# Scan stage: half fills and half scans, 16 decay buffers, TensorE's program without a loop, rounding on ScalarE

**Trace summary.** One profiled execution on the slowest core, in us unless ns is written; L12 is line 12 of the kernel. 1 busy time (PEld: TensorE's weight loads), 2 busy tenths in 40 slices (PEclk: granted clock), 3 DMA queues, 4 the chain that ended last, 5 costly groups with the idle time before them and its releaser, 6 DMA issues. The chain is left out here.

```text
span 4871.4 us, 94527 instructions
## 1 busy us (share of the span) xinstructions
PE 3803.1 (78%) x34074; PEld 2313.6 (47%) x34106; DVE 3052.3 (63%) x4044; ACT 2380.3 (49%) x3586; POOL 2384.8 (49%) x2053
## 2 busy tenths in 40 slices
PE   5898888788888788788368777777777777786797
PEld 3566222244444222355246555555555555565232
DVE  3434666577777677565657666667666667676332
ACT  2332545466666344335345555555555555553354
POOL 7511000155555111235658777777777777786100
PEclk9998999899999899889778888888888888887899
DMA  3000000000000000000145555555555555553001
GB/s 78 16 1 10 23 0 0 5 2 2 2 2 2 1 0 0 0 0 1 41 148 186 170 169 173 166 168 173 168 167 178 170 177 169 177 178 122 0 0 35
DMA packets 174751, 374.79 MB, mean 77 GB/s; under 512 B 95708, under 2 KB 104296, under 8 KB 141288
## 3 DMA queue, kind: packets, MB, share of 16 engines
q1 hardware_dynamic: 170344, 365.94, 24.5%
q0 software_dynamic: 4096, 4.20, 0.5%
HBM read 355.32 MB, written 14.75 MB: 76 GB/s over the span
## 5 line engine op out<-in xcount | busy, mean ns | idle before, releaser
L2353 DVE TENSOR_TENSOR_SCAN G_state<-G_decays,G_drive_ps 128x512 f32<-128x512 f32 x1024 | 1178.5, 1203 | 570.2 <-PE G_drive_ps L2630 342.6
L2407 POOL TENSOR_TENSOR G_state<-G_state,G_c_wide 128x512 f32<-128x512 f32 x1024 | 1282.2, 1276 | 484.5 <-DVE G_state L2353 427.8
L2630 PE MATMUL G_drive_ps<-G_diag,G_duT 32*128 32x128 f32 x8192 | 364.1, 319 | 440.5 <-DVE G_state L2353 329.6
L2646 PE MATMUL G_y_ps<-ident,G_state 128*128 128x128 f32 x4096 | 618.1, 299 | 0.9 <-POOL G_state L2407 0.9
L2646 PEld LDWEIGHTS G_y_ps<-ident,G_state 128*128 128x128 f32 x4096 | 515.9, 155 | 145.2 <-issue 102.3
L2630 PEld LDWEIGHTS G_drive_ps<-G_diag,G_duT 32*128 32x128 f32 x8192 | 303.9, 215 | 501.0 <-DVE G_state L2353 349.4
L2488 ACT ACTIVATE G_decays<-G_dt,G_af 128x508 f32<-128x508 f32 x512 | 337.7, 709 | 1.6 <-DVE G_state L2353 1.2
L2488 ACT ACTIVATE G_decays<-G_dt,G_ab 128x508 f32<-128x508 f32 x512 | 332.1, 710 | 0.7
L1226 POOL TENSOR_TENSOR C_e<-C_e 128x512 f32<-128x512 f32 x128 | 162.4, 1269 | 263.0 <-ACT C_e L1286 263.0
L869 DVE TENSOR_TENSOR L0m_hid<-L0m_hid,L0m_cw_ps 128x1024 f32<-128x1024 f32 x128 | 156.2, 1220 | 138.1 <-PE L0m_cw_ps L1008 109.2
L1365 PE MATMUL C_eT_ps<-ident,C_e 128*128 128x128 f32 x1024 | 167.3, 286 | 74.4 <-ACT C_eT L1292 74.4
(11 more groups left out here) (440 smaller groups left out, 7778.2 us busy)
## 6 DMA issues: line engine op xcount, KB each, us to landing
G_c_wide<-G_c_rows SPq DMA_DIRECT2D x256, 1024.0 KB, 5.2
G_diag<-G_blocks SPq DMA_DIRECT2D x256, 256.0 KB, 5.8
h<-in_positions_dram SPq DMA_DIRECT2D x1, 4096.0 KB, 12.9
G_xn_rows<-G_xn_chunk SPq DMA_DIRECT2D x8, 512.0 KB, 2.6
G_xn<-G_xn_rows SPq DMA_DIRECT2D x32, 128.0 KB, 3.9
G_c_rows<-G_low SPq DMA_DIRECT2D x256, 8.0 KB, 3.8
out_dram<-h SPq DMA_DIRECT2D x1, 4096.0 KB
G_blocks<-G_state SPq DMA_DIRECT2D x2, 1056.0 KB
```

What stands on the lines that cost most here:

```text
L2353: nc.vector.tensor_tensor_scan(state[:, slot % RING, :], decays[:, slot % DEEP, :, :].rearrange("p g t -> p (g t)"), fed, 0.0, ALU.mult, A ...
L2407: nc.gpsimd.tensor_tensor(here, here, c_wide[:, slot // QUAD % 2, slot % QUAD, :], ALU.mult).then_inc(weighted, 1)
L2630: ins = nc.tensor.matmul(drive_ps[:, g, b * P:(b + 1) * P].rearrange("p (j s) -> p j s", s=QUAD), duT[rows, k, b, :], diag[rows, k, b, :, ...
L2646: ins = nc.tensor.matmul(y_ps[:, k, g * P:(g + 1) * P], state[:, slot % RING, g * P:(g + 1) * P], ident[:, :], start=False, stop=(s == NST ...
```

**Starting point.**

- time, median of 3 runs: 4871.29 us (4862.24 to 4876.28)
- profiled execution, its own time: 4873.19 us
- span of its trace: 4871.4 us
- busy share of the span: TensorE, VectorE, ScalarE, GpSimd: 78%, 63%, 49%, 49%
- mean granted TensorE clock: 0.89 of full speed
- scans on VectorE, whole kernel: 1024 of 1203 ns mean, 1178.5 us busy, 570.2 us idle ahead of them
- weighing on GpSimd, whole kernel: 1024 of 1276 ns mean, 1282.2 us busy, 484.5 us idle ahead
- fills on TensorE, whole kernel: 8192 matmuls, 364.1 us busy, 440.5 us idle ahead

**Computes.**

```python
def _mamba(x, in_w, conv_w, conv_b, xproj_w, dt_w, dt_b, A_log, D_param, out_w):
    ...
    xz = x @ in_w.T
    xin, z = jnp.split(xz, 2, axis=-1)
    ...
    xc = jax.nn.silu(conv.swapaxes(1, 2) + conv_b)
    x_dbl = xc @ xproj_w.T
    dt_low = x_dbl[..., :DT_RANK]
    Bm = x_dbl[..., DT_RANK:DT_RANK + D_STATE]
    Cm = x_dbl[..., DT_RANK + D_STATE:]
    dt = jax.nn.softplus(dt_low @ dt_w.T + dt_b)
    A = -jnp.exp(A_log)

    def step(h, inps):
        dt_t, B_t, C_t, u_t = inps
        dA = jnp.exp(dt_t[:, :, None] * A)
        h = dA * h + dt_t[:, :, None] * B_t[:, None, :] * u_t[:, :, None]
        y = jnp.einsum('bdn,bn->bd', h, C_t)
        return (h, y)
    ...
    y = ys.swapaxes(0, 1) + D_param * xc
    y = y * jax.nn.silu(z)
    return y @ out_w.T
```

**Modification.** The drive of a quad (four slots) is filled in two halves, of sequences 0, 1 and 2, 3 of the tile (`side` 0 and 1, 256 columns each), and each slot is scanned in two instructions of 256 columns: for each quad first the four scans of side 0, then the four of side 1. The fill of a side waits for the four scans of that side in the quad before. There are 16 decay buffers in place of 8, and ScalarE makes the decays eight slots ahead of the scans (the last eight slots of a tile make the first eight decays of the next). TensorE adds up a state eight slots back in place of six, and its program for the stage is written out for all 34 passes in place of the loop; the other engines keep theirs. In the softplus, the rounding of `1 + mag` goes from one VectorE instruction to two of ScalarE, and the subtraction after it from GpSimd to VectorE, so that GpSimd has two instructions a tile fewer. Some lines that rename semaphores are left out.

```diff
@@ -2143,9 +2143,11 @@
     h, ident = S["h"], S["ident"]
     SLOTS = 2 * NST
     RING = 16
-    DEEP = 8
+    DEEP = 16
     QUADS = SLOTS // QUAD
-    LAG = 6
+    LAG = 8
+    SPAN = COLS // 2
+    AHEAD = 8
     per_slot = [n for q in range(QUADS) for n in ((1, 1, 1, 2) if q in (2, 3, 4, 5) else (0, 1, 1, 1))]
     due = [list(range(sum(per_slot[:j]), sum(per_slot[:j + 1]))) for j in range(SLOTS)]
...
@@ -2268,7 +2270,7 @@
                 def spread_blocks(n, k):
 
                     sp.wait_ge(blocks_written, 16 * G * (n + 1))
-                    wait_reuse(sp, filled, QUADS // 2 * (n * 2 + k - 1))
+                    wait_reuse(sp, filled, QUADS * (n * 2 + k - 1))
...
-                def round_off(k, n):
-
-                    wait_reuse(dve, dt_ready, n * 2 + k - 1)
-                    nc.vector.tensor_scalar(rounded[:, k, :], mag[:, k, :], 1.0, 1.0, ALU.add, ALU.subtract).then_inc(rounded_ready, 1)
+                def remainder(k, n):
+
+                    kk = n * 2 + k
+                    dve.wait_ge(rounded_ready, kk + 1)
+                    dve.wait_ge(clip_ready, kk + 1)
+                    nc.vector.tensor_tensor(clip[:, k, :], clip[:, k, :], rounded[:, k, :], ALU.subtract).then_inc(rest_ready, 1)
...
-                def scan(slot, n):
-
-                    m = n * SLOTS + slot
-                    if slot % QUAD == 0:
-                        dve.wait_ge(filled, n * QUADS + slot // QUAD + 1)
-                    dve.wait_ge(decay_ready, m + 1)
-                    wait_reuse(dve, summed, m - RING + 1)
-                    fed = drive_ps[:, :, :].rearrange("p g (t s) -> p (g t) s", s=QUAD)[:, :, slot % QUAD]
-                    nc.vector.tensor_tensor_scan(state[:, slot % RING, :], decays[:, slot % DEEP, :, :].rearrange("p g t -> p (g t)"), fed,
+                def scan(slot, side, n):
+
+                    quad, i, m = slot // QUAD, slot % QUAD, n * SLOTS + slot
+                    if i == 0:
+                        dve.wait_ge(filled, (n * QUADS + quad) * 2 + side + 1)
+                    if side == 0:
+                        dve.wait_ge(decay_ready, m + 1)
+                        wait_reuse(dve, summed, m - RING + 1)
+                    here = slice(side * SPAN, (side + 1) * SPAN)
+                    fed = drive_ps[:, :, :].rearrange("p g (t s) -> p (g t) s", s=QUAD)[:, here, i]
+                    nc.vector.tensor_tensor_scan(state[:, slot % RING, here], decays[:, slot % DEEP, :, :].rearrange("p g t -> p (g t)")[:, here], fed,
                                                  0.0, ALU.mult, ALU.add).then_inc(scanned, 1)
...
@@ -2360,7 +2366,7 @@
                             silu_u(j // 4, f, 1 - p)
                         if j in (8, 12):
                             clipped(j // 12, f)
-                            round_off(j // 12, f)
+                            remainder(j // 12, f)
...
@@ -2372,24 +2378,19 @@
                             silu_z(1, n)
                         if j == 24:
                             gate(0, n)
-                        scan(j, n)
+                        for i in range(2):
+                            scan(j // QUAD * QUAD + j % 2 * 2 + i, j % QUAD // 2, n)
...
             def _(pool):
-                def remainder(k, n):
-                    kk = n * 2 + k
-                    pool.wait_ge(clip_ready, kk + 1)
-                    pool.wait_ge(rounded_ready, kk + 1)
-                    nc.gpsimd.tensor_tensor(rounded[:, k, :], clip[:, k, :], rounded[:, k, :], ALU.subtract).then_inc(dt_chain, 1)
-
                 def time_step(k, n, p):
                     kk = n * 2 + k
-                    pool.wait_ge(dt_chain, kk + 1)
+                    pool.wait_ge(rest_ready, kk + 1)
                     pool.wait_ge(ln_ready, kk + 1)
                     wait_reuse(pool, decay_ready, (kk - (1 if k == 0 else 3)) * NST)
-                    nc.gpsimd.tensor_tensor(dt[:, k * (1 + p), :], mag[:, k, :], rounded[:, k, :], ALU.add).then_inc(dt_ready, 1)
+                    nc.gpsimd.tensor_tensor(dt[:, k * (1 + p), :], mag[:, k, :], clip[:, k, :], ALU.add).then_inc(dt_ready, 1)
...
@@ -2402,15 +2403,13 @@
                     m = n * SLOTS + slot
                     if slot % QUAD == 0:
                         pool.wait_ge(c_in[slot // QUAD % 2], 16 * (n * (SLOTS // QUAD // 2) + slot // (2 * QUAD) + 1))
-                    pool.wait_ge(scanned, m + 1)
+                    pool.wait_ge(scanned, (n * QUADS + slot // QUAD) * 2 * QUAD + QUAD + slot % QUAD + 1)
                     here = state[:, slot % RING, :]
                     nc.gpsimd.tensor_tensor(here, here, c_wide[:, slot // QUAD % 2, slot % QUAD, :], ALU.mult).then_inc(weighted, 1)
...
@@ -2461,17 +2460,21 @@
                     nc.scalar.activation(mag[:, k, :], (ring1 if k else ring0)[:, :], ACT.Abs).then_inc(mag_ready, 1)
                     act.wait_ge(mag_ready, kk + 1)
                     nc.scalar.activation(mag[:, k, :], mag[:, k, :], ACT.Exp, scale=-1.0).then_inc(exp_ready, 1)
+                    act.wait_ge(exp_ready, kk + 1)
+                    wait_reuse(act, rest_ready, kk - 1)
+                    nc.scalar.activation(rounded[:, k, :], mag[:, k, :], ACT.Copy, bias=1.0).then_inc(plus_ready, 1)
+                    act.wait_ge(plus_ready, kk + 1)
+                    nc.scalar.activation(rounded[:, k, :], rounded[:, k, :], ACT.Copy, bias=-1.0).then_inc(rounded_ready, 1)
 
                 def logarithms(n):
                     for k in range(2):
                         act.wait_ge(clip_ready, n * 2 + k + 1)
-                        act.wait_ge(rounded_ready, n * 2 + k + 1)
                         nc.scalar.activation(mag[:, k, :], mag[:, k, :], ACT.Ln, bias=1.0).then_inc(ln_ready, 1)
...
@@ -2484,7 +2487,7 @@
                     k, s = slot // NST, slot % NST
                     if s == 0:
                         act.wait_ge(dt_ready, n * 2 + k + 1)
-                    wait_reuse(act, scanned, n * SLOTS + slot - DEEP + 1)
+                    wait_reuse(act, scanned, n * (2 * SLOTS) + (slot - DEEP) // QUAD * (2 * QUAD) + QUAD + slot % QUAD + 1)
                     nc.scalar.activation(decays[:, slot % DEEP, :, 1:], dt[:, k * (1 + p), :].rearrange("p (g t) -> p g t", g=G)[:, :, 1:],
                                          ACT.Exp, scale=S["G_a" + DIRS[k]][:, s:s + 1]).then_inc(decay_ready, 1)
 
@@ -2493,8 +2496,9 @@
                     if j == 0 and isinstance(n, int) and n == -1:
                         spread(0, 0)
                         tanh_u(0, 0)
-                    if exists(n):
-                        decay(j, n, p)
+                    tile, side = (n, p) if j + AHEAD < SLOTS else (f, 1 - p)
+                    if exists(tile):
+                        decay((j + AHEAD) % SLOTS, tile, side)
...
-                def fill(quad, n):
+                def fill(quad, side, n):
 
                     k, part = quad // (QUADS // 2), quad % (QUADS // 2)
-                    if part == 0:
+                    if part == 0 and side == 0:
                         pe.wait_ge(duT_ready, n * 2 + k + 1)
                         pe.wait_ge(diag_in[k], 16 * G * (n + 1))
-                    wait_reuse(pe, scanned, n * SLOTS + quad * QUAD)
+                    wait_reuse(pe, scanned, n * (2 * SLOTS) + (quad - 1) * 2 * QUAD + QUAD * (side + 1))
                     for b in range(BLKS):
-                        for g in range(G):
+                        for g in (2 * side, 2 * side + 1):
                             rows = slice(g * BLK, (g + 1) * BLK)
                             ins = nc.tensor.matmul(drive_ps[:, g, b * P:(b + 1) * P].rearrange("p (j s) -> p j s", s=QUAD), duT[rows, k, b, :],
                                                    diag[rows, k, b, :, part * QUAD:(part + 1) * QUAD], start=True, stop=True)
...
                     if j % QUAD == 0 and exists(n):
-                        fill(j // QUAD, n)
+                        fill(j // QUAD, 1, n)
+                    if j % QUAD == 2:
+                        tile, quad = (n, j // QUAD + 1) if j < SLOTS - QUAD else (f, 0)
+                        if exists(tile):
+                            fill(quad, 0, tile)
...
@@ -2687,7 +2695,9 @@
                                 skip_input(back // NST, tile, p if a >= LAG else 1 - p)
                             add_state(back, tile)
 
-                sweep(pe, slot, SLOTS)
+                for n in range(-1, TILES + 1):
+                    for j in range(SLOTS):
+                        slot(j, n, n % 2)
```

More of the change, by code:

```diff
@@ L2184, in mamba @@
         names = ("turned xp_ready conv_ready th_ready u_ready z_ready zth_ready zg_ready low_ps low_ready dt_ps mag_ready exp_ready ln_ready "
-                 "clip_ready rounded_ready dt_chain dt_ready du_ready bt_ps bt_ready blocks_written duT_ps duT_ready filled decay_ready "
+                 "clip_ready plus_ready rounded_ready rest_ready dt_ready du_ready bt_ps bt_ready blocks_written duT_ps duT_ready filled decay_ready "
```

(6 more changed lines are left out.)

**After the run.** The kernel now needs 5.4% less time.

The changed kernel takes 4600.53 us (median of 4 runs, 4596.03 to 4632.44) against 4870.64 us before: a ratio of 0.9461, 95% interval 0.9415 to 0.9506, 270 us less. A time here is the median of the executions at the usual speed; one slower execution, of the changed kernel with the loop put back, is left out of its time. All of the gain comes out of the scan stage: from the first scan to the last it was 1982 us (2484.0 to 4466.2), and is 1706 us (2489.6 to 4195.7). The profile after has a span of 4602.3 us and a mean granted TensorE clock of 0.93 (0.89 before).

What follows compares the result with a forecast made beforehand. The prediction took TensorE as the tightest engine, tied in order to VectorE and GpSimd: 54 to 55 us a tile, not 63, some 8.3 us over 30 tiles, about 250 us less, giving 4620 us, range 4510 to 4720.

Steps and rivals of the forecast that it cites:

- three gains: Scan stage: shorter waits of VectorE for fills and for decays, and no TensorE issue gaps; together about 250 us.
- fill waits: VectorE's idle time before scans for fills, 300.4 us in 27 tiles; most was to go with halves.
- decay waits: VectorE's idle time before scans for decays, 198.1 us in 27 tiles; most was to go with decays eight slots ahead.
- issue gaps: TensorE's fills in the scan stage: 109.4 us of gaps, taken for the loop's jumps, to go without the loop.
- 54 to 55 us in place of 63: Scan stage, time a tile after the change against before: some 8.3 us less over 30 tiles, about 250 us.
- one half of the drive is filled while the other is scanned, so most of the fill wait goes: Scan stage: filling and scanning by halves overlaps them; most of VectorE's 300.4 us idle for fills goes.
- the doubled scans: VectorE: twice as many scans add 0 to 0.12 us a slot, at most 3.8 us a tile.
- 49 plus its waits: TensorE's time in us a tile of the scan stage after the change, making it the tightest engine.
- two GpSimd operations less: GpSimd loses two operations of 1.27 us a tile, leaving it 45 us a tile.
- ScalarE's passes as free: ScalarE's four more passes were to fit in its idle time; it was busy 33.2 us a tile before.

**Why the prediction was right, and where it was not.**

The time was forecast as 4620 us and came out at 4600.5, within the range. The forecast took three gains, all in the scan stage (fill waits, decay waits, issue gaps), and priced only the tile as a whole, 54 to 55 us in place of 63. That total was right partly by luck: the half fills lost 41 us where they were to be a gain, and as the forecast gave its gains no sizes of their own, what made up for that can't be told.

*What made the time shorter.* The main cause is TensorE's written-out program together with the decays made eight slots ahead (the lead): with these two alone the kernel took 4632.1 us, 239 of the 270 us less. One path, by medians: the program without the loop alone 4871 to 4739 (132 us less); the decays eight slots ahead with 16 buffers added, 4632 (107 less); the rounding on ScalarE, the subtraction on VectorE and the lag of 8 added, 4560 (72 less, not separated from one another); half fills and half scans added, 4600.5 (41 more). The shares depend on the order: the lead alone gives 84, the loop's removal after it 155.

*The half fills and half scans.* The step "one half of the drive is filled while the other is scanned, so most of the fill wait goes" failed in its net. The wait did shrink (219.2 to 127.4 us over the kernel, against the version with whole fills), but the same kernel with whole fills and scans took 4559.8 us, 41 less. VectorE's waits for the next tile's preparation, which TensorE feeds, rose from 15.6 to 113.7 us and took back what the fills gave. The forecast priced the doubled scans and no cost on TensorE. The fill's 32 matmuls go over four groups of 32 rows and took 1.17 us; the half fill's 16 go over two groups and take 1.16 us, because each group still gets eight matmuls, one every 0.11 us. That length of a half fill could only be seen once it had run, but the trace of before shows the four groups' matmuls beginning together. Eight more such fills are 9.3 us a tile; TensorE's busy time rose from 44.0 us a tile with whole fills to 51.6. A whole fill merely reordered by pairs of groups took 1.72 us and the kernel 208 us longer.

*TensorE as the tightest engine.* Forecast at "49 plus its waits" for a tile of 54 to 55 us; measured 51.6 busy in 53.2 us. The ranking was right, and the 49 came near by two errors that offset each other. It was the busy time of before, at a granted clock of 0.85; with whole fills in the faster kernel TensorE's same work took 44.0 us a tile at 0.95, and the half fills then added 7.6, at 0.98. The clock matters that much: in the kernel with halves and no lead a half fill took 2.08 us in a stretch granted 0.50 (1.2 GHz) and 1.16 us in one granted 1.00 (2.4 GHz).

*The loop.* That the issue gaps of TensorE's fills came from the loop's jumps was right: they were 109.4 us in 27 tiles, none is left with the program written out, and that edit alone gave 132 us over the kernel. At the turn that was looked at the gaps are 5.05 and 3.58 us; the 14 turns cost 9.4 us each on the mean. The Trainium skill, Runtime: NRT & Kernel Launch, section Instruction fetch mechanics, says that a taken branch to a target outside the current window of the instruction memory waits for a DMA; the trace agrees in that the gaps vanish with the loop and that the queue for instructions moves 3 packets in the 17 us around that turn, against 7 in the 110 us behind it. That each gap is the wait for one of them is not shown.

*The decays' lead.* That decays made eight slots ahead would end most of the decay wait was right: the scans' waits for decays go from 227.6 us to about 20. The forecast named no wait behind it. In the kernel with the loop 100 us of it came back as waits for fills, and the lead alone gave 84 us.

*The doubled scans.* The estimate that twice as many scans cost 0 to 0.12 us a slot holds: four half scans take 2.42 us, a slot 1.21 us against 1.14, 2.3 us a tile.

*The rounding.* The forecast counted two GpSimd operations less and ScalarE's passes as free. Together with the longer lag, the moved rounding and subtraction gave 72 us where the lead was there; without the lead the same kernel took 4869.9 us, 131 more than with the old rounding and a lag of 6. Of rounding and lag, none was run alone.

**What to carry to other kernels.**

Splitting a step to overlap it can lose where a part costs the engine that makes it as much as the whole did: look for operations that are fast because neighbours run side by side, and keep the set that runs together in one part. Ask of every wait that is to go which wait stands behind it; here each of the lead and the loop's removal was worth more with the other. A change that adds work to an engine which others wait for in order (here ScalarE's two passes for each direction) may need a lead to hide it, and each part should be timed without the others, since one of four parts cost 41 us inside a gain of 270.

**What the runs showed of the hardware that was not expected.**

Matmuls with a contraction of 32 rows (32x128, fp32) begin together on different row groups, 4 to 7 ns apart, and 0.11 us apart on the same group. So 16 on two groups take 1.16 us and 32 on four take 1.17 us; 32 ordered by pairs of groups take 1.72 us. These are durations at a granted clock of 1.00.

A turn of a loop of two tiles on TensorE costs 9.4 us on the mean in the kernel before, in one or two gaps in which it issues nothing.

VectorE's subtraction of two fp32 tensors in SBUF varies, where the scans (one source in PSUM) don't. Line views of after (duration min/median/max in ns):

```profile
L2335 DVE TENSOR_TENSOR G_clip<-G_clip,G_rounded x64: 693/1274/1801, 2471.2 to 4111.1; 128x512 f32<-128x512 f32 x64
```

```profile
L2359 DVE TENSOR_TENSOR_SCAN G_state<-G_decays,G_drive_ps x2048: 652/660/690, 2489.6 to 4195.7; 128x256 f32<-128x256 f32 x187
```

The trace shows with what it goes. One case, from the timelines of GpSimd and VectorE (start, duration in us): a weighing, the subtraction, the next weighing.

```profile
2564.85 1.28 POOL L2408 TENSOR_TENSOR G_state<-G_state,G_c_wide 128x512 f32<-128x512 f32 x1
```

```profile
2565.41 1.27 DVE L2335 TENSOR_TENSOR G_clip<-G_clip,G_rounded 128x512 f32<-128x512 f32 x1
```

```profile
2566.09 1.73 POOL L2408 TENSOR_TENSOR G_state<-G_state,G_c_wide 128x512 f32<-128x512 f32 x1
```

The subtraction ends 0.55 us after the end of the weighing that was under way, and so it does in 58 of the 62 cases of the scan stage, whether it begins 0.01 or 1.1 us into that weighing. Begun early it takes up to 1.80 us, begun near the weighing's end it takes 0.70. The weighing behind it takes 1.72 us in place of 1.27 (medians). So the two engines hold each other up for most of an instruction. This lengthens VectorE's subtraction, and it takes back part of what GpSimd gained by giving it away.
